# Mixture-of-experts decoder layer: router weights moved behind the down product

### What does this kernel compute?

```python
g = jnp.einsum('bsh,ehf->ebsf', x, w_gate)
u = jnp.einsum('bsh,ehf->ebsf', x, w_up)
h = jax.nn.silu(g) * u
expert_out = jnp.einsum('ebsf,efh->ebsh', h, w_down)
cw = router_probs * gate_weights
cw = cw / (jnp.sum(cw, axis=-1, keepdims=True) + 1e-09)
out = jnp.einsum('ebsh,bse->bsh', expert_out, cw)
```

### What does the change do?

Gate and up both read the plain tokens (`x2H`, `x2L`, now double-buffered). Each expert's four down products form a sum of their own in `y_ps`; VectorE multiplies that bank by the expert's router weights and, from the second expert on, adds the result to `ysum`. As `y_ps` is held transposed (tokens along the columns), the weights are transposed in VectorE, written to device memory and read back broadcast to all partitions (`cwb`, two buffers). The sum is transposed into a half of a `pair` bank that was unused at that point. The three ring banks are used in turn. The attention steps are placed anew in `AT` (not shown but for the new steps), and the steps that made `xs`, `xsH` and `xsL` are gone.

```diff
 AT = {
...
-        ("cw",): (27, 2), ("xs0",): (30, 1)},
+        ("cw",): (28, 0), ("th",): (30, 0)},
...
+        ("tl",): (30, 1)},
...
+        ("vd", "A", 1): (7, 1), ("st",): (18, 2), ("cs",): (30, 0)}}
...
-GATE_BANK, UP_BANK, XS_BANK = (0, 2, 2, 1), (1, 0, 0, 2), 1
...
+                    elif name == "cs":
+                        sp.wait_ge(cw_ready, g + 1)
...
+                        for i in range(P // BLK):
+                            sp.dma_start(cwd[:, i, :], cwT[BLK * i:BLK * (i + 1), :]).then_inc(cw_out, 16)
...
+            def load_share(f, e):
+                if E * f + e >= NCW:
+                    sp.wait_ge(y_taken, E * f + e - NCW + 1)
+                sp.dma_start(cwb[:, e % NCW, :, :].rearrange("p b t -> p (b t)"),
+                             shares[e:e + 1, :].broadcast_to([P, TOK])).then_inc(cwb_in[e % NCW], 16)
...
-            def scaled_tokens(f, e, bank):
-
-                pe.wait_ge(xs_ready, E * f + e + 1)
-                for b in range(T):
-                    ins = nc_pe.transpose(bank[:, b * P:(b + 1) * P], xs[:, b, :], ident)
-                ins.then_inc(xsT_done, 1)
...
             def down(f, n):
+                e, c = n // FC, n % FC
                 pe.wait_ge(hH_ready, NCH * f + n + 1)
                 pe.wait_ge(hL_ready, NCH * f + n + 1)
-                e, c = n // FC, n % FC
+                if c == 0 and E * f + e > 0:
+                    pe.wait_ge(y_taken, E * f + e)
                 three(y_ps[:, :], (2, e), c * P, hH[:, n % 4, :], hL[:, n % 4, :],
-                      n == 0, n == NCH - 1).then_inc(down_done, 1)
+                      c == 0, c == FC - 1).then_inc(down_done, 1)
...
-                        three(ring[GATE_BANK[c]][:, :], (0, e), c * P, x2H[:, :], x2L[:, :], True, True)\
+                        if at > 1:
+                            pe.wait_ge(h_ready, at - 1)
+                        three(ring[2 * at % 3][:, :], (0, e), c * P, x2H[:, f % 2, :], x2L[:, f % 2, :], True, True)\
...
+                        if at > 0:
+                            pe.wait_ge(silu_ready, at)
+                        three(ring[(2 * at + 1) % 3][:, :], (1, e), c * P, x2H[:, f % 2, :], x2L[:, f % 2, :], True, True)\
                             .then_inc(up_done, 1)
...
-            def scaled_high(f, e, bank, first=False):
-                act.wait_ge(xsT_done, E * f + e + 1)
-                if not first:
-                    act.wait_ge(up_done, NCH * f + FC * (e - 1))
-                sc.copy(xsH[:, e % 2, :], bank).then_inc(xsH_ready, 1)
...
-            def scaled_low(f, e, bank):
-                dve.wait_ge(xsH_ready, E * f + e + 1)
-                ve.tensor_tensor(xsL[:, e % 2, :], bank, xsH[:, e % 2, :].bitcast(F32), ALU.subtract)\
-                    .then_inc(xsL_ready, 1)
...
+            def take_y(f, e):
+
+                dve.wait_ge(down_done, NCH * f + FC * (e + 1))
+                dve.wait_ge(cwb_in[e % NCW], 16 * ((E * f + e) // NCW + 1))
+                if e == 0 and f > 0:
+                    dve.wait_ge(yt_done, f)
+                if (E - 1) * f + e > 1:
+                    dve.wait_ge(sum_done, (E - 1) * f + max(e - 1, 0))
+                ve.tensor_tensor((yexp if e else ysum)[:, :, :], y_ps[:, :].rearrange("p (b t) -> p b t", b=T),
+                                 cwb[:, e % NCW, :, :], ALU.mult).then_inc(y_taken, 1)
+
+            def add_expert(f, e):
+
+                dve.wait_ge(y_taken, E * f + e + 1)
+                if e > 1:
+                    dve.wait_ge(sum_done, (E - 1) * f + e - 1)
+                ve.tensor_tensor(ysum[:, :, :], ysum[:, :, :], yexp[:, :, :], ALU.add).then_inc(sum_done, 1)
...
                         .then_inc(h_ready, 1)
+                    if n >= 6 and n % FC == 2:
+                        take_y(f, n // FC - 1)
                     if n == 2 and before is not None:
+                        take_y(before, E - 1)
+                    if n >= 11 and n % FC == 3:
+                        add_expert(f, n // FC - 1)
...
-            def scaled(f, e):
-
-                pool.wait_ge(xsT_done, E * f + e)
-                po.tensor_tensor(xs[:, :, :], x2[:, :, :], cw[:, :, e:e + 1].broadcast_to([P, T, P]), ALU.mult)\
-                    .then_inc(xs_ready, 1)
```

More of the change, by code:

```diff
@@ L131, in steps_of @@
     return steps
-GATE_BANK, UP_BANK, XS_BANK = (0, 2, 2, 1), (1, 0, 0, 2), 1
-DVE_ATT_LINKS = 22
+NCW = 2
+DVE_ATT_LINKS = 23
 DVE_FFN_LINKS = 3
@@ L167, in build_decoder @@
         y_ps = ps("y_ps", [P, BANK])
-        xs_ps = ring[XS_BANK]
-        xs0_ps = pair[PAIR["rt"]][:, 1, :]
+        bias_ps = ring[1]
+        turn_ps = pair[PAIR["sc_last"]][:, 1, :]
         h_at = -(-nc.sbuf_base // 32) * 32
@@ L192, in build_decoder @@
         hH = sb("hH", [P, 4, 512], F32R)
[L193 to L196, removed]
+        ysum, yexp = sb("ysum", [P, T, P]), sb("yexp", [P, T, P])
+        x2H, x2L = sb("x2H", [P, 2, 512], F32R), sb("x2L", [P, 2, 512], F32R)
         yo = sb("yo", [P, T, P])
@@ L230, in build_decoder @@
         Vx = big[0:LC, 4 * TOK + T * LC:].rearrange("p (b d) -> p b d", b=T)
-        x2 = sb("x2", [P, T, P])
+        x2 = [sb(f"x2_{n}", [P, T, P]) for n in range(2)]
         smax = sb("smax", [P, 2 * SBLK * NQ])
@@ L244, in build_decoder @@
         lmax, lsum, lrec = (sb(n, [P, 2 * T]) for n in ("lmax", "lsum", "lrec"))
-        cw = sb("cw", [P, T, E])
+        cw = sb("cw", [P, E, T])
+        cwT = sb("cwT", [P, E * T])
+        cwb = sb("cwb", [P, NCW, T, P])
         csum, crec = sb("csum", [P, T]), sb("crec", [P, T])
@@ L250, in build_decoder @@
         v_atr = nc.dram_tensor("v_atr", [DIL, T, BLK, P], F32, kind="Internal").ap()
+        cwd = nc.dram_tensor("cwd", [E * T, P // BLK, BLK], F32, kind="Internal").ap()
+        shares = cwd.rearrange("(e b) i t -> e (b i t)", e=E)
         params_in, loc_out, atr_out = sem("params_in"), sem("loc_out"), sem("atr_out")
@@ L270, in build_decoder @@
             "x2_ready", "x2T_ready", "lg_ready", "elg_ready", "cw_ready"))
-        x2H_ready, x2L_ready, x2r_ready = sem("x2H_ready"), sem("x2L_ready"), sem("x2r_ready")
-        xs_ready, xsT_done, xsH_ready, xsL_ready = sem("xs_ready"), sem("xsT_done"), sem("xsH_ready"), sem("xsL_ready")
+        x2H_ready, x2L_ready = sem("x2H_ready"), sem("x2L_ready")
+        cw_out, y_taken, sum_done = sem("cw_out"), sem("y_taken"), sem("sum_done")
+        cwb_in = [sem(f"cwb_in{n}") for n in range(NCW)]
         gate_done, up_done, down_done = sem("gate_done"), sem("up_done"), sem("down_done")
         silu_ready, h_ready, hH_ready, hL_ready = sem("silu_ready"), sem("h_ready"), sem("hH_ready"), sem("hL_ready")
-        yT_ready, yt_done, r3_ready, var3_ready, rstd3_ready, out_ready = (sem(n) for n in (
-            "yT_ready", "yt_done", "r3_ready", "var3_ready", "rstd3_ready", "out_ready"))
+        yt_done, r3_ready, var3_ready, rstd3_ready, out_ready = (sem(n) for n in (
+            "yt_done", "r3_ready", "var3_ready", "rstd3_ready", "out_ready"))
         att_link, ffn_link, setup_link = sem("att_link"), sem("ffn_link"), sem("setup_link")
@@ L371, in step @@
                                              .rearrange("r b k c -> k (r b) c")).then_inc(vatr_in, 16)
+                    elif name == "cs":
+                        sp.wait_ge(cw_ready, g + 1)
+                        if not first:
+                            for n in range(NCW):
+                                sp.wait_ge(cwb_in[n], 16 * E // NCW * g)
+                        for i in range(P // BLK):
+                            sp.dma_start(cwd[:, i, :], cwT[BLK * i:BLK * (i + 1), :]).then_inc(cw_out, 16)
                     elif name == "st" and before is not None:
@@ L378, in run_att, with run_ffn, chunk @@
                 return step
+            def load_share(f, e):
[3 more added lines that the diff above has]
+                             shares[e:e + 1, :].broadcast_to([P, TOK])).then_inc(cwb_in[e % NCW], 16)
+            def run_ffn(f, last=False):
+                def chunk(n, place):
+                    if place:
+                        return
+                    if n == 0:
+                        sp.wait_ge(cw_out, 16 * (P // BLK) * (f + 1))
+                    for e in range(E):
+                        if n == max(0, FC * (e - NCW) + 8):
+                            load_share(f, e)
+                    if n == 12 and last:
+                        store(f - 1)
+                return chunk
             sp.sem_inc(out_stored, 16)
@@ L387, in _ @@
             walk("SP", None, run_att(0, first=True))
-            walk("SP", no_ffn, run_att(1))
+            walk("SP", run_ffn(0), run_att(1))
             for i in range(2, G - 1):
-                walk("SP", no_ffn, run_att(i, before=i - 2))
-            walk("SP", no_ffn, run_att(G - 1, last=True, before=G - 3))
-            store(G - 2)
+                walk("SP", run_ffn(i - 1), run_att(i, before=i - 2))
```

(155 more changed lines are left out.)

4 lines of the change are left out of this document (removed), and 33 rows, old and new, of the table AT.

### What did one profiled run look like?

How to read it: one execution, slowest core, us unless ns; L and a number is a source line. 1 busy time by engine, 2 the same in 40 slices (tenths; PEclk the granted TensorE clock), 3 DMA queues, 4 the chain that set the end, 5 groups by cost and what they waited for, 6 DMA issues and landing times.

```text
span 1632.6 us, 43451 instructions
## 1 busy us (share of the span) xinstructions
PE 1546.6 (95%) x17414; PEld 1256.6 (77%) x17414; DVE 870.3 (53%) x1738; ACT 1061.5 (65%) x1892; POOL 1123.0 (69%) x972
## 2 busy tenths in 40 slices
PE   4469999999999999999999999999999999999997
PEld 3357878888787887888888787887888888787876
DVE  4245565646446464655646455564655656465443
ACT  2345767767576675757767575775767677675764
POOL 5556676867568585776867667685766768576665
PEclk8579999999999999999999999999999999999999
DMA  4310010101001010010101001010100101000000
GB/s 110 104 29 9 7 37 1 42 2 29 16 1 43 2 38 6 22 23 1 42 3 34 10 14 30 2 42 2 29 16 4 40 1 42 3 18 17 1 8 7
DMA packets 123835, 36.18 MB, mean 22 GB/s; under 512 B 85747, under 2 KB 121589, under 8 KB 123637
## 3 DMA queue, kind: packets, MB, share of 16 engines
q1 hardware_dynamic: 122400, 32.97, 8.8%
q10 hardware_dynamic: 1236, 0.44, 0.1%
HBM read 21.80 MB, written 11.57 MB: 20 GB/s over the span
## 4 chain that ended last, share of the span: by engine, by line
PE 94%; issue 2%; POOL 1%; ACT 1%; DVE 1%; SPq 0%; ACTq 0%; DMA 0%; POOLq 0%; DVEq 0%
PE ring L579 16%; PE ring L581 14%; PE ring L580 14%; PE y_ps L579 8%; PE y_ps L581 7%; PE y_ps L580 7%; PE pair L510 7%; PE pair L419 5%; PE ring L412 3%; PE pair L428 1%; PE pair L558 1%; PE pair L450 1%; PE pair L521 1%; PE pair L540 1%; PE pair L546 1%
## 5 line engine op out<-in xcount | busy, mean ns | idle before, releaser
L1118 POOL TENSOR_TENSOR hL<-sh,hH 128x512 fp32r<-128x512 f32 x512 | 659.5, 1293 | 361.1 <-ACT hH L774 358.5
L810 ACT ACTIVATE sh<-ring 128x512 f32<-128x512 f32 x512 | 306.8, 599 | 336.9 <-PE ring L581 303.3
L1015 DVE TENSOR_TENSOR sh<-sh,ring 128x512 f32<-128x512 f32 x512 | 347.6, 681 | 282.9 <-PE ring L581 194.7
L774 ACT CAST hH<-sh 128x512 fp32r<-128x512 f32 x512 | 314.0, 613 | 6.1 <-DVE sh L1015 6.1
L579 PE MATMUL ring<-x2H,wH 128*128 128x512 f32 x512 | 218.9, 428 | 2.1 <-DVE x2L L991 2.1
L579 PE MATMUL y_ps<-hH,wH 128*128 128x512 f32 x512 | 217.2, 424 | 3.2 <-POOL hL L1118 2.3
L579 PE MATMUL ring<-xsH,wH 128*128 128x512 f32 x512 | 215.2, 420 | 0.0
L581 PE MATMUL ring<-x2H,wL 128*128 128x512 f32 x512 | 202.1, 395 | 0.0
L581 PE MATMUL ring<-xsH,wL 128*128 128x512 f32 x512 | 201.4, 393 | 0.0
L580 PE MATMUL ring<-x2L,wH 128*128 128x512 f32 x512 | 201.3, 393 | 0.0
L581 PE MATMUL y_ps<-hH,wL 128*128 128x512 f32 x512 | 201.2, 393 | 0.0
(11 more groups left out here) (143 smaller groups left out, 2464.9 us busy)
## 6 DMA issues: line engine op xcount, KB each, us to landing
x_in<-in_x SPq DMA_DIRECT2D x16, 256.0 KB, 3.0
v_loc<-vS SPq DMA_DIRECT2D x64, 64.0 KB, 1.8
Vst<-v_loc SPq DMA_DIRECT2D x128, 32.0 KB, 1.9
out<-yo SPq DMA_DIRECT2D x16, 256.0 KB, 2.4
v_atr<-vS SPq DMA_DIRECT2D x48, 64.0 KB, 2.0
Vst<-v_loc SPq DMA_DIRECT2D x192, 8.0 KB, 1.7
Vst<-v_atr SPq DMA_DIRECT2D x128, 24.0 KB, 1.8
sh<-in_w_gate SPq DMA_DIRECT2D x8, 256.0 KB, 3.7
```

Of the source, the lines that this page charges most:

```text
L774: sc.copy(hH[:, n % 4, :], sh[:, n % 4, :]).then_inc(hH_ready, 1)
L810: sc.activation(sh[:, n % 4, :], ring[GATE_BANK[n % FC]][:, :], ACT.Silu).then_inc(silu_ready, 1)
L1015: ve.tensor_tensor(sh[:, n % 4, :], sh[:, n % 4, :], ring[UP_BANK[n % FC]][:, :], ALU.mult)\
L1118: po.tensor_tensor(hL[:, n % 4, :], sh[:, n % 4, :], hH[:, n % 4, :].bitcast(F32), ALU.subtract)\
```

### How fast was the old version?

| | |
|---|---|
| time, median of 3 runs | 1641.94 us (1638.41 to 1643.73) |
| profiled execution | 1634.42 us, span 1632.6 us |
| PE matmul busy | 1546.6 us, 95% of the span |
| PE weight load busy | 1256.6 us, 77% |
| VectorE busy | 870.3 us, 53% |
| ScalarE busy | 1061.5 us, 65% |
| GpSimd busy | 1123.0 us, 69% |

### What did the forecast say?

The prediction took TensorE to bound the kernel: 1642 us less 60 us for 128 transpose blocks, other engines counted as nothing and late takes about balanced by looser waits, gives 1582 us, range 1566 to 1604.

### Faster or slower?

Faster: a run takes 2.6% less time than it did.

The kernel takes 1600.98 us (median of 4 runs, 1597.74 to 1604.01) against 1642.84 us before on the same chip: ratio 0.9738, interval 0.9712 to 0.9763, so 2.6% faster, some 42 us. The forecast was 1582 us, in a range from 1566 to 1604. The profiled execution has a span of 1595.8 us, 36.8 us less than the one before.

A forecast was written before the change was run, and what follows sets the result against it.

The forecast's parts named there:

- The cause: TensorE, 94% of the chain of waits, sets the end; the change takes out its transposes of scaled tokens, 3% of it.
- The price of a block: On TensorE, a block of four transposes costs 0.47 us, slowed restart included; 128 blocks give 60 us.
- VectorE's additions take about 0.7 us each: VectorE's 112 added additions cost about 0.7 us each, by its multiply of the same size (0.69 us); VectorE has room.
- A few us, balanced by looser waits: Late VectorE takes where attention's work lies between cost a few us, about balanced by looser waits at expert borders.
- the single bank: Down bank at expert borders: VectorE's take ends with some 0.3 us to spare; if mostly delayed, 128 waits return 70 us.
- All on the path: All 60 us of the 128 transpose blocks on TensorE lie on the path and come off the kernel's time.

### Why the forecast had the right way and the right cause, and 18 us too much

**The cause.** The forecast said that TensorE sets the end and that the transposes of the scaled tokens leave its path. That is the main cause of the 42 us. In the traces they took 3.18 us of a 96.43 us group before and nothing after; with 128 blocks of four transposes put back into the kernel after, read by nobody, it took 1650.25 us against 1646.04 us for the kernel before (ratio 1.002, where the change had 0.974). That is 46 us, the whole gain.

**The price of a block: a little high.** The forecast took 0.47 us a block, the restart behind it included, 60 us in all. From start to start the blocks held 53.3 us, 0.42 us each. Restarts after an interruption of the long products (intervals of 0.245 to 0.36 us instead of 0.227) fell only from 445 to 414 in 14 groups, though 112 blocks went: 43 of these stood beside an attention step, which keeps its restart; why the others freed so few isn't shown.

**"VectorE's additions take about 0.7 us each": the step that failed.** The additions of one expert's result to the sum took 1.48 us in the mean, median 1.65 us:

```profile
L983 DVE TENSOR_TENSOR ysum<-ysum,yexp x112: 677/1648/2264, 133.0 to 1586.1; 128x512 f32<-128x512 f32 x112
...
L975 DVE TENSOR_TENSOR ysum<-y_ps,cwb x16: 676/676/690, 117.3 to 1530.7; 128x512 f32<-128x512 f32 x16
```

This is the view of the tile `ysum` after (ns: shortest, median, longest). The forecast priced the addition by the multiply of the same size, but that one reads PSUM and one operand of SBUF, while the addition reads two of SBUF. The trace tells the two apart: multiplies that lie wholly under a GpSimd instruction take 0.69 us like the rest, and so does the one addition that meets no GpSimd instruction. But 96 of the 112 additions began while GpSimd worked at an instruction of 512 or more columns, and each of them ended 0.55 us after that instruction's end, whenever it began. The delay works the other way too: the 30 subtractions `hL` of GpSimd that began during an addition took 1.74 us, the others 1.29 us. The Trainium skill, "SBUF — State Buffer", section "Who interferes with whom", says that a VectorE instruction with two SBUF inputs contends with a GpSimd instruction that reads SBUF, and that the one that came second waits until the other is through; the trace agrees, with the 0.55 us and the 1.74 us, save beside GpSimd's power on 4 columns (1.02 us), where 15 additions took 0.68 us.

**"A few us, balanced by looser waits": it was 11 us, and elsewhere.** The forecast looked for the price of VectorE's work at the single bank in which an expert's down products add up and which VectorE must read before the next expert's begin. There it cost nothing: in the last group VectorE's multiply out of the bank ended at 1571.95 us, 0.5 us ahead of the next down product. Nor was there anything to balance it: in the 14 groups before, the only wait of a feed-forward product that the profile lists is 0.9 us, once. The price came by a detour: the long addition delayed the cross-attention residual, that delayed GpSimd's layer norm, and behind it stood the subtraction that the down product of chunk 23 needs. TensorE lost 0.76 us in every group. With that one addition done two chunks later the kernel took 1588.41 us, ratio 0.9675 in place of 0.9738, about 10 us less, and 17 of these waits became 2. An addition of 0.69 us in that place would have ended 0.97 us sooner than the 1.66 us that one took, more than TensorE lost; that the forecast price alone would have spared the wait is an estimate from these numbers, and no run shows it.

**The new table, which the forecast left without a price.** With every attention step at its old place the kernel after took 1623.29 us (ratio 0.9857): some 20 us of the gain needs the new places. TensorE, ahead of the old table, then waits in each group for the layer norm, for VectorE's transpose and for silu, 1.27 us together. The same shows from the other side: three of four transposes taken out of the kernel before freed some 42 us on TensorE, and the kernel gained 23 us. "All on the path" held only together with the table. The kernel after also comes to its first gate product 4.3 us sooner, and the old table gives 4.0 of them back.

**What stays open.** The attention-value products took 7.74 us a group before and 8.40 us after, and TensorE's waits for instructions in them grew from 13.4 to 23.9 us in 14 groups; that is some 10 us of this one execution. Without the broadcast loads of the router weights it was 7.97 us, with these products at their old places 8.07 us, and neither kernel was faster by more than the noise (ratios 0.9732 and 0.9759), so the cause isn't settled. The sum, in the profiled executions: 53 us of transposes, 4 us at the start and 2.5 us at the transposes of the result gained; 11 us for `hL`, 10 us for attention-value and some 2 us of small items lost; 37 us left. That the time lies in the range owes something to luck: the 6.5 us that the forecast didn't name offset part of the losses, and without them it would have been about 1607 us, above the 1604 us at which the range ends.

### What carries over to other kernels?

An engine at 94% of the chain pays out in full what is taken off it only if the steps that it meets sooner are ready sooner; here some 23 of 42 us came without that. After such a change look for the waits that it newly runs into, and place the steps of the other engines anew. Price a VectorE instruction by one with the same kinds of operands, not only the same size, and look at what GpSimd does meanwhile. Then follow what stands behind it in the order of every engine that waits for it; an in-order engine passes a delay on to work that has nothing to do with it.

### What did the runs show of the hardware?

- An addition of 128x512 elements on VectorE, both operands in SBUF, took 0.69 us beside an idle GpSimd and up to 2.26 us beside a busy one: it ended 0.55 us after the GpSimd instruction under way. A multiply of the same size that reads PSUM took 0.69 us in either case.
- TensorE's instructions come in packets of 16 KB that took 1.01 us each before and 1.09 us after. In the stretch of small matmuls TensorE runs out of them, in the 14 groups for up to 1.7 us at a time before and 1.9 us after, and it does so at other places in each group. That it is the fetch shows in the packets: each of these waits, 17 before and 29 after, ended 1.2 to 1.5 us after a packet had landed. From the timeline before, 130 and 14 small matmuls with such a wait between them:

```profile
422.87 1.55 PE L510 MATMUL pair<-late,Vst 64*32 64x16 f32 x130
426.11 0.42 PE L510 MATMUL pair<-late,Vst 64*32 64x11 f32 x14 [1.69 <-issue]
```
